# Resampling in blocks of 27 output rows, two upsampling blocks side by side, downsampling by column phases

## What was changed

The output rows are cut into five blocks of 27 rows (the last has 20). For one block, both row parities of the upsampled image that it needs (2 x 32 rows with the halo) are computed at once: they fill the 128 output partitions together with both column parities q, which are stacked in the same matrix. The input rows of a block fit in 64 partitions, so two blocks, one fed from partitions 0 to 63 and one from 64 to 127, are issued alternately on the two row halves of TensorE; the fifth block is done as two sets of four images, and its input rows 32 to 95 are first copied by DMA to both halves. Downsampling takes, for each block, all 8 images by a quarter of the columns (256 columns), and gives four column phases i of 27 rows on 108 partitions, with 10 column shifts. ScalarE copies each result from PSUM, 4 DMAs for each block move the phases to the 128 rows, and VectorE adds them to the images after the last one.

The banded matrices become slices of the same tables in DRAM, cut out by more and smaller DMAs (pieces of 112 to 128 bytes for the upsampling, 108 bytes for the downsampling) into buffers that GpSimd clears first. The last set is now split in the resampling stage. Lines of the old `stage_resample_conv` that fall away stand in the kernel above and are left out here.

```diff
--- before.py
+++ after.py
@@ -2253,6 +2253,14 @@
 EXPERT_COLS = EXP * 128 + EXP
 
 
+BAND = 27
+BLOCKS = (HW + BAND - 1) // BAND
+SHIFTS = 7
+TURNS = 4
+DOWN = TAPS // 2 + TURNS
+POS = HW // TURNS + 2
+
+
 class LateBuffers:
 
 
@@ -2266,30 +2274,54 @@
         x_halves = [[t[:, h:h + 2, :, :, :].rearrange("p g q s d -> p (g q s d)") for t in self.x] for h in (0, 2)]
         w = [t[:, :, :, :].rearrange("p h k f -> p (h k f)") for t in self.w]
 
-        self.sizes = 2 * 7, 2 * 6, 2 * TAPS
-        homes = x_halves[0], x_halves[1], w
-        self.bands = [[matrices(t[:, 0:128 * size]) for t in home] for home, size in zip(homes, self.sizes)]
-        mid = 2 * 4 * 4 * PADW
-        self.mid = [t[:, 2 * FT * 64 * QP - mid:].rearrange("p (u m i w) -> p u m i w", u=2, m=4, w=PADW) for t in w]
+        first, second, third = 2 * SHIFTS * 128, SHIFTS * 128, DOWN * TURNS * BAND
+        self.bands = [[t[:, 0:first] for t in x_halves[0]], [t[:, 0:second + third] for t in x_halves[1]]]
+        self.up = [[matrices(t) for t in self.bands[0]], [matrices(t[:, 0:second]) for t in self.bands[1]]]
+        self.down = [t[:, second:].rearrange("p (t i a) -> p t i a", i=TURNS, a=BAND) for t in self.bands[1]]
+        self.mid = [t[:, 0:BLOCKS * 8 * TURNS * POS].rearrange("p (k g f s) -> p k g f s", g=8, f=TURNS, s=POS) for t in w]
         flat = lambda t: t[:, :, :].rearrange("p k e -> p (k e)")
-        self.v = [flat(t)[:, 0:2 * 4 * PADW].rearrange("p (u i w) -> p u i w", u=2, w=PADW) for t in stu.me]
-        self.loaded = [k.sem(f"s11_bands{n}_loaded") for n in range(3)]
-        self.high, self.ready = k.sem("s11_bands_high"), [k.sem(f"s11_bands{n}_ready") for n in range(3)]
-
-    def load(self, sp, n):
-        first = (0, self.sizes[0], 0)[n]
-        sp.dma_start(self.bands[n][1].bitcast(F32),
-                     sub(self.a[("gu_d", "gu_d", "gd_d")[n]], 256 * first, [[1, 128], [256, self.sizes[n]], [1, 128]]))\
-          .then_inc(self.loaded[n], 16)
-
-    def split_high(self, s, n):
-        s.wait_ge(self.loaded[n], 16)
-        s.activation(self.bands[n][0], self.bands[n][1].bitcast(F32), ACT.Copy).then_inc(self.high, 1)
-
-    def split_low(self, v, n):
-        v.wait_ge(self.high, self.FIRST_PARTS + n)
-        high, low = self.bands[n]
-        v.tensor_tensor(low, low.bitcast(F32), high.bitcast(F32), ALU.subtract).then_inc(self.ready[n], 1)
+        self.v = [flat(t)[:, 0:8 * PADW].rearrange("p (u i w) -> p u i w", u=2, w=PADW) for t in stu.me]
+        self.vm = [flat(t)[:, 8 * PADW:12 * PADW].rearrange("p (i w) -> p i w", w=PADW) for t in stu.me]
+        self.zeroed = k.sem("s11_bands_zeroed")
+        self.loaded = [k.sem(f"s11_bands_loaded_{n}") for n in ("first", "second", "rest")]
+        self.high, self.ready = k.sem("s11_bands_high"), [k.sem(f"s11_bands{n}_ready") for n in range(2)]
+
+    def clear(self, p, n):
+
+        p.memset(self.bands[n][1].bitcast(F32), 0.0).then_inc(self.zeroed, 1)
+
+    def load_up(self, sp, block, half, n, first, row):
+
+        raw, loaded = self.up[n][1].bitcast(F32), self.loaded[2 * n + first // SHIFTS]
+        for q in range(2):
+            for p in range(2):
+                skip = {0: (0, 2 + p), BLOCKS - 1: (BLOCKS * BAND - HW + 3 - p, 0)}.get(block, (0, 0))
+                lo, hi = skip[0], 32 - skip[1]
+                sp.dma_start(raw[64 * half:64 * half + 64, first + q:first + SHIFTS, 64 * q + 32 * p + lo:64 * q + 32 * p + hi],
+                             sub(self.a["gu_d"], 512 * SHIFTS * q + 257 * p + 98 - BAND * block + row + lo,
+                                 [[1, 64], [512, SHIFTS - q], [1, hi - lo]])).then_inc(loaded, 16)
+
+    def load_down(self, sp):
+
+        raw = self.down[1].bitcast(F32)
+        for q in range(2):
+            for p in range(2):
+                at = 64 * q + 32 * p
+                for i in range(TURNS):
+                    sp.dma_start(raw[at:at + 32, 1 - q + i:1 - q + i + TAPS // 2, i, :],
+                                 sub(self.a["gd_d"], 512 * (1 - q) + 257 * p + 98, [[1, 32], [1024, TAPS // 2], [1, BAND]]))\
+                      .then_inc(self.loaded[2], 16)
+
+    def split_high(self, s):
+        s.wait_ge(self.loaded[2], 16 * self.REST_DMAS)
+        s.activation(self.bands[1][0], self.bands[1][1].bitcast(F32), ACT.Copy).then_inc(self.high, 1)
+
+    def split_low(self, v):
+        v.wait_ge(self.high, self.FIRST_PARTS + 1)
+        high, low = self.bands[1]
+        v.tensor_tensor(low, low.bitcast(F32), high.bitcast(F32), ALU.subtract).then_inc(self.ready[1], 1)
+
+    PAIR_DMAS, REST_DMAS = 8, 24
 
 
 class ExpertTables:
@@ -2375,19 +2407,24 @@
                     load_x(m // PER_GROUP + 1)
                 sp.wait_ge(filt_done, m - RING + 1)
                 stu.load_tile(sp, m)
-                if m == PER_GROUP * (NGROUPS - 2) + RING:
-
-                    sp.wait_ge(filt_done, PER_GROUP * (NGROUPS - 2))
-                    late.load(sp, 0)
-
-            sp.wait_ge(filt_done, TILES)
-            late.load(sp, 1)
-            sp.wait_ge(m_done, STEPS - 1)
-            late.load(sp, 2)
-            for n in range(3):
-                sp.wait_ge(late.loaded[n], 16)
-
-        BAND_PARTS = [slice(2 * i, 2 * i + 2) for i in range(late.FIRST_PARTS)]
+                h = m - PER_GROUP * (NGROUPS - 2) - RING
+                if 0 <= h < 4:
+                    sp.wait_ge(late.zeroed, 1)
+                    late.load_up(sp, (0, 3, 1, 4)[h], h % 2, 0, SHIFTS * (h // 2), 64 * (h % 2))
+
+            sp.wait_ge(late.zeroed, 2)
+            for h in range(2):
+                late.load_up(sp, 2, h, 1, 0, 32)
+            late.load_down(sp)
+
+        @block.gpsimd
+        def _(p):
+            p.wait_ge(filt_done, PER_GROUP * (NGROUPS - 2))
+            late.clear(p, 0)
+            p.wait_ge(filt_done, TILES)
+            late.clear(p, 1)
+
+        BAND_PARTS = [slice(256 * i, 256 * i + 256) for i in range(late.FIRST_PARTS)]
 
         def next_part(n, q):
 
@@ -2408,8 +2445,10 @@
                 act.activation(xs[0][:, u, i, :, :], xq[:, u, i, :, :], ACT.Copy).then_inc(xs_high, 1)
             elif i < parts:
                 high, raw = late.bands[0]
-                act.wait_ge(late.loaded[0], 16)
-                act.activation(high[:, BAND_PARTS[i], :], raw[:, BAND_PARTS[i], :].bitcast(F32), ACT.Copy).then_inc(late.high, 1)
+                act.wait_ge(late.loaded[0], 16 * late.PAIR_DMAS)
+                if 256 * i + 256 > 128 * SHIFTS:
+                    act.wait_ge(late.loaded[1], 16 * late.PAIR_DMAS)
+                act.activation(high[:, BAND_PARTS[i]], raw[:, BAND_PARTS[i]].bitcast(F32), ACT.Copy).then_inc(late.high, 1)
 
         def next_x_low(v, n, q):
             g, i, parts = next_part(n, q)
@@ -2421,8 +2460,8 @@
             elif i < parts:
                 high, low = late.bands[0]
                 v.wait_ge(late.high, i + 1)
-                v.tensor_tensor(low[:, BAND_PARTS[i], :], low[:, BAND_PARTS[i], :].bitcast(F32),
-                                high[:, BAND_PARTS[i], :].bitcast(F32), ALU.subtract).then_inc(late.ready[0], 1)
+                v.tensor_tensor(low[:, BAND_PARTS[i]], low[:, BAND_PARTS[i]].bitcast(F32),
+                                high[:, BAND_PARTS[i]].bitcast(F32), ALU.subtract).then_inc(late.ready[0], 1)
 
         def spread(t, n, q):
             return t[:, n % 2, :, 64 * q:64 * q + 64]
@@ -2472,7 +2511,6 @@
             for i in range(4):
                 act.wait_ge(turned, i + 1)
                 act.activation(yt[:, i, :], banks[:, i, :], ACT.Copy).then_inc(turned_copied, 1)
-            late.split_high(act, 1)
 
         @block.vector
         def _(v):
@@ -2508,7 +2546,6 @@
             link(ins)
             for j in range(OWN):
                 v.bn_stats(k.st[:, j, :], k.own[:, j, :])
-            late.split_low(v, 1)
 
         @block.tensor
         def _(pe):
@@ -2605,154 +2642,171 @@
 def stage_resample_conv(k, late, experts):
 
     nc, a = k.nc, k.a
...
+    PAIRS = ((0, 3), (0, 3), (1, 4), (1, 4), (2, 2))
+    CHUNKS = 2 * len(PAIRS)
+    ORDER = 0, 3, 1, 4, 2
+    RAWS, SLOTS = 4, 3
     with ExitStack() as ctx:
         sb = lambda name, shape, dt=F32: k.sb(name, shape, dt, ctx=ctx)
         mean, var, rstd, root, tmp, bias = (sb(f"s11_{n}", [128, OWN]) for n in ("mean", "var", "rstd", "root", "tmp", "bias"))
...
+        v_raw, m_raw = sb("s11_v_raw", [128, 2, 4, HW]), sb("s11_m_raw", [128, RAWS, 4 * HW])
+        z_out, z_rows = sb("s11_z_out", [128, BLOCKS, 8 * HW // TURNS]), sb("s11_z_rows", [128, TURNS, 8, HW // TURNS])
+        v_in, v_mid, mid, up = late.v, late.vm, late.mid, late.up
+        ps_m = k.ps("s11_psm", [128, 2 * SLOTS, 512], ctx)
         ps_z = k.ps("s11_psz", [128, 2, 512], ctx)
         loaded = k.sem("s11_loaded")
         chain, var_ready, root_ready = k.sem("s11_chain"), k.sem("s11_var_ready"), k.sem("s11_root_ready")
```

(161 more changed lines are left out.)

## The program it belongs to

```python
        # up_filter, dn_filter: 12 x 12 taps, outer products, SLOPE = 0.2, GAIN = sqrt(2)
        x = x + bias
        x = x.reshape(B * C, 1, H, W)
        x = jnp.repeat(jnp.repeat(x, UP_FACTOR, axis=2), UP_FACTOR, axis=3)
        x = _conv_same(x, up_filter)
        x = jax.nn.leaky_relu(x, negative_slope=SLOPE) * GAIN
        x = _conv_same(x, dn_filter)
        x = x[:, :, ::DN_FACTOR, ::DN_FACTOR]
        return x.reshape(B, C, OUT_SIZE, OUT_SIZE)
...
    x = x + _L1_conv_ref(_ln_c(x), L1_conv_bias, L1_conv_up_filter, L1_conv_dn_filter)
```

## Baseline

| | us |
|---|---|
| time, median of 3 runs | 664.53 (663.04 to 664.63) |
| the profiled execution's own time | 663.62 |
| its span, slowest core (core 5) | 661.8 |
| spans of the 8 cores | 652.2 to 661.8 |

### Its profile

One profiled execution on the slowest core, in us unless ns is written; L12 is line 12 of the kernel. 1 busy time (PEld: TensorE's weight loads), 2 busy tenths in 40 slices (PEclk: granted clock), 3 DMA queues, 4 the chain that ended last, 5 costly groups with the idle time before them and its releaser, 6 DMA issues. The chain is left out here.

```text
span 661.8 us, 11115 instructions; the slowest of 8 cores (652.2 to 661.8 us)
## 1 busy us (share of the span) xinstructions
PE 476.7 (72%) x4086; PEld 358.7 (54%) x4086; DVE 444.1 (67%) x1063; ACT 298.3 (45%) x559; POOL 198.0 (30%) x360
## 2 busy tenths in 40 slices
PE   0568353999375697875137099999999948999694
PEld 0446211222043675662125079999999836787482
DVE  3969876999434778896862168888888465230368
ACT  1246022544164587552365167777777323220052
POOL 0286275897453613543452100000000000000016
PEclk9989577799876799896567589999999967999876
DMA  4599548724777000200037443333451510000001
GB/s 128 180 247 301 164 88 172 173 64 96 157 160 195 8 1 0 73 1 0 20 90 191 113 120 98 103 100 103 105 129 38 126 48 20 1 0 1 0 1 32
DMA packets 70696, 60.40 MB, mean 91 GB/s; under 512 B 12545, under 2 KB 65793, under 8 KB 69234
## 3 DMA queue, kind: packets, MB, share of 16 engines
q1 hardware_dynamic: 67986, 51.69, 30.9%
q0 software_dynamic: 1344, 6.29, 3.5%
q10 hardware_dynamic: 1312, 1.70, 1.5%
HBM read 43.50 MB, written 12.11 MB: 84 GB/s over the span
## 5 line engine op out<-in xcount | busy, mean ns | idle before, releaser
L2492 DVE TENSOR_TENSOR s_w_low<-s_banks,s_w_high 128x1024 fp32r<-128x1024 f32 x64 | 78.4, 1224 | 25.9 <-ACT s_w_high L2464 25.1
L2464 ACT ACTIVATE s_w_high<-s_banks 128x1024 fp32r<-128x1024 f32 x64 | 65.8, 1028 | 33.1 <-PE s_banks L2530 33.1
L2634 POOL MEMSET stu_me_high<- 128x24 f32 x2 | 0.2, 122 | 174.4 <-POOLq L2336 174.4
L2530 PE MATMUL s_banks<-stu_t_high,s_x_high 64*128 64x256 f32 x256 | 36.8, 284 | 17.8 <-DVE s_x_low L2483 17.8
L2546 PE MATMUL s_banks<-s_w_high,stu_me_high 64*128 64x256 f32 x256 | 36.6, 283 | 0.6 <-DVE s_w_low L2492 0.6
L2546 PE MATMUL s_banks<-s_w_high,stu_mo_high 64*128 64x256 f32 x256 | 36.6, 283 | 0.6 <-DVE s_w_low L2492 0.6
L2530 PE MATMUL s_banks<-stu_t_high,s_x_low 64*128 64x256 f32 x256 | 36.2, 279 | 0.0
L2530 PE MATMUL s_banks<-stu_t_low,s_x_high 64*128 64x256 f32 x256 | 36.1, 279 | 0.0
L2546 PE MATMUL s_banks<-s_w_low,stu_me_high 64*128 64x256 f32 x256 | 35.8, 276 | 0.0
L2546 PE MATMUL s_banks<-s_w_high,stu_me_low 64*128 64x256 f32 x256 | 35.8, 276 | 0.0
L2546 PE MATMUL s_banks<-s_w_high,stu_mo_low 64*128 64x256 f32 x256 | 35.7, 275 | 0.0
(11 more groups left out here) (483 smaller groups left out, 1555.6 us busy)
## 6 DMA issues: line engine op xcount, KB each, us to landing
stu_t_low<-g_d SPq DMA_DIRECT2D x64, 144.0 KB, 2.8
s_x_low<-xt_d SPq DMA_DIRECT2D x7, 512.0 KB, 5.3
stu_room<-in_M_phi_plus SPq DMA_DIRECT2D x6, 512.0 KB, 9.7
stu_room<-in_M_phi_minus SPq DMA_DIRECT2D x6, 512.0 KB, 10.0
acts<-in_x SPq DMA_DIRECT2D x4, 512.0 KB, 9.3
xn_d<-acts SPq DMA_DIRECT2D x8, 256.0 KB, 6.4
g_d<-big SPq DMA_DIRECT2D x4, 512.0 KB, 6.4
big<-xf_d SPq DMA_DIRECT2D x8, 256.0 KB, 5.5
```

What stands on the lines that cost most here:

```text
L2464: act.activation(spread(w[0], n, q), product(n * QP + q), ACT.Copy).then_inc(w_high, 1)
L2492: v.tensor_tensor(spread(w[1], n, q), product(n * QP + q), spread(w[0], n, q).bitcast(F32), ALU.subtract)\
L2530: mm = pe.matmul(psw[:, m % SLOTS, half, WIDTH * to:WIDTH * to + WIDTH], xs[xh][rows, g % XRING, q, s, :], tf[th][rows, m % (HIGH_RING, RI ...
L2634: p.memset(t[..., edge].bitcast(F32), 0.0).then_inc(padded, 1)
```

## Measured

Faster: a run takes 2.8% less time than it did.

The changed kernel takes 646.5 us against 664.6 us before (medians of four runs): 18.1 us less. The ratio is 0.9723, 95% interval 0.9703 to 0.9744; it leaves out one of the four runs of the changed kernel, 671.0 us, in which four cores ran at a lower clock (0.73 to 0.77 against 0.85 and 0.86), and alone would give 18.4 us. The profiled execution took 646.8 us; its slowest core is core 5, as before, with a span of 645.0 us.

What follows compares the result with a forecast made beforehand. TensorE alone was taken to set the resampling stage's length. From 664.5 us: 28 less for TensorE, 1.8 less for the split, 6.3 more for the end, 1 for clock, 2 for small pieces: 644 us, range 635 to 657.

Steps and rivals of the forecast that it cites:

- Upsampling in pairs: Resampling stage: 105 pairs of 64-row, 512-column matmuls at about 0.235 us, 24.7 us, plus 2 us while the clock rises.
- Downsampling: Resampling stage: 150 matmuls of 256 columns at 0.117 us each, 17.6 us, where 144 matmuls took 33.5 us.
- The new end: End of resampling: last block's copy, four DMAs and their issue 4.7 us, later adds and statistics 1.6 us; 6.3 us more.
- The split between the stages: Before resampling: VectorE's split of the matrices goes behind the first normalisation, 1.8 us less.
- The small pieces: Matrix loads in and behind the filter loop: 2 us allowed for late tiles or a late last set.
- Clock after the longer idle time: After the longer end of resampling: the longer idle time costs about 1 us of clock.

## Afterwards

### Why the prediction held, and where its terms were off

The forecast was 644 us (635 to 657), faster. The kernel took 646.5 us instead of 664.6. The main cause is TensorE's time in the resampling stage, 72.3 us from the start of the first to the start of the last matmul before and 46.4 us after, on a stage that TensorE alone bounds: it has no gap between them.

- **Upsampling in pairs: right.** The forecast took 105 pairs of 64-row matmuls at 0.235 us and 2 us at the low clock, 26.7 us; the stretch is 26.9 us, where it was 38.3. It rested on pairs of the filter stage that were 0.116 us apart for 256 columns. With the same matmuls issued one row half after the other the kernel took 698.0 us: at the same clock 0.43 us then carries one matmul instead of two, and the granted clock stayed at 0.50 (1.2 GHz) besides. The Trainium skill (TensorE: Matmul & The Clock Gate, Part 3) says that matmuls on different row groups run at the same time; this trace agrees.
- **Downsampling: right in kind, the term too small.** Forecast 17.6 us at 0.117 us a matmul, measured 19.5 us at 0.130. The step that failed is that the pace of the filter stage, 0.117 us for 256 columns, was taken over for other reads. A matmul of the downsampling reads 8 runs of 32 columns; at 2 of the 10 column shifts the runs begin at a multiple of 4 elements, and those went at 0.120 us, the others at about 0.130. With all runs begun at such a place the 150 took 17.7 us, 0.118 us each; all then read the same columns too, so the place is the likely cause and not the only one left. Still, 256 columns instead of 512 in about as many matmuls made this the larger half of the gain: 33.5 to 20.2 us.
- **The new end: right.** The results now change partitions by DMA before VectorE adds them. Forecast 6.3 us more, measured 6.8: from the start of the last matmul to the end of the last statistics 2.0 us before and 8.8 after. Of it, 4.3 us pass between ScalarE's last copy and the first add. Without these moves the end took 4.5 us and the kernel 642.7 us, 3.0 us less by the ratios to the kernel before.
- **The split between the stages: right.** Moving VectorE's split of the last matrices behind the first normalisation was to save 1.8 us, and 2.0 us were measured.
- **The small pieces: seen, but sized too low.** For matrices loaded in small pieces among the filter loop's tile loads 2 us were allowed, and the loop lost 4.7 us in the median of the cores (3.9 to 7.0). Three other kernels with the same load lost 2.4, 3.3 and 3.9 us in the median, and single cores from nothing to 6.9. On the slowest core the tile load that was waited for started 4.8 us later behind these DMAs and landed in 8.3 us instead of 2.8; by an estimate from these times it took both to make the wait of 5.2 us. Loaded in pieces of 512 bytes instead, the set cost the loop nothing on any core, and the kernel took 642.5 us with two DMAs and 641.1 us with fourteen. The pieces are of 88 to 128 bytes: those of the last block of rows, 88 and 92 bytes, are smaller than the text on the change says. The last set, 6,400 pieces behind the loop, delayed nothing: TensorE reached the last of its five groups of pairs, which needs it, without a gap.
- **Clock after the longer idle time: not there.** 1 us was allowed for a lower clock behind the longer end; the rest of the kernel behind the resampling took 38.5 us on the slowest core, and 38.4 before.

Added up, TensorE saved 25.9 us and not 28, the end cost 0.5 us more than forecast and the loop 2.7 us more; the clock cost 1 us less, and the rest some 0.1 us less. By the measured terms the forecast would have been 648 us. That the kernel took 646.5 us, only 2.5 us above the forecast, owes some 2 us to a gain outside these terms that no run places, and is to that extent luck.

### What to carry to other kernels

Where an operand needs only 64 rows, issue the two row halves alternately, and check in the timeline that two matmuls start together; the same matmuls in blocks by half were slower than the full-height kernel they replaced. Judge a prefetch by what else shares its queue and how many pieces it has, not by its bytes: this one shrank from 896 to 754 KB and took 2.4 to 4.7 us (medians of four kernels) from a loop that it does not belong to. A result that must change partitions through DMA costs its issue and its landing once, at the end, and that belongs in the sum.

### What was not expected of the hardware

- **The clock with one row half.** TensorE, busy without a gap for 76 us with 64-row matmuls one at a time, kept a granted clock of 0.50. From the same low clock after 10 to 11 us of idle time, 128-row matmuls had a mean of 0.95 over 38.3 us and pairs of 64 rows 0.91 over 26.9 us. The Trainium skill (TensorE: Matmul & The Clock Gate, Part 1) says that the throttled clock is the default and that activity releases it. Here TensorE was active for the whole 76 us, and the clock was released only in the downsampling behind it, on all 8 cores.
- **Small pieces and the DMA engines.** While the small pieces were loaded, 5,575 packets passed in 14.6 us and took 49.6% of the engines' time; with pieces of 512 bytes 2,098 packets passed in 9.6 us and took 64.4%. Both counts hold the packets of the tile loads. By size, the median packet of 116 to 128 bytes took 13 ns, of 512 bytes 27 ns, of a tile (1,152 bytes) 51 ns. So the engines were on average not full when the tiles came late; where the pieces queued, no run shows. The Trainium skill (DMA: Bandwidth & Descriptors, Why small descriptors are slow) puts a fixed cost on every packet. The trace agrees: a quarter of the bytes took about half the time, and packets of 4 bytes still took 9 ns.
- **Column runs.** A matmul of 256 columns in 8 runs took about 0.130 us where the runs did not begin at a multiple of 4 elements and 0.118 to 0.120 us where they did; that the place is the cause is likely and not shown.
- **Strided writes.** ScalarE's high part, written with a stride into the phases, took 1.17 us for 512 columns instead of 0.63, and VectorE's low part, which also reads the high part with that stride, 1.13 us instead of 0.69. It cost nothing, since both waited for TensorE.
